# A cross-attention kernel: another beginning, a shorter root chain on GpSimd, and unread TensorE products in the first steps

## The chip, the cores and the metric

One core of one Trainium2 chip. The time is the device time of one execution in microseconds (us); before the change it is 326.39, the median of three runs (326.36 to 327.14). The engines are TensorE (PE; PEld is its loading of weights), VectorE (DVE), ScalarE (ACT), GpSimd (POOL) and SyncE (SP), which issues the DMAs. Each has its own queue of instructions and works it in order; they wait for one another through semaphores.

## The reference

128 batches of 64 queries and 64 keys of width 128, in float32; 16 heads of 8.

```python
def _ada_ln(x, c, W_ss, b_ss):
    h = (x - mean(x)) / sqrt(var(x) + 1e-5)
    scale, bias = split(silu(c) @ W_ss + b_ss, 2)
    return (1 + scale)[:, None, :] * h + bias[:, None, :]
xq, xkv = _ada_ln(x, cond, Wss_q, bss_q), _ada_ln(ctx, cond, Wss_kv, bss_kv)
q = xq @ Wq + bq                       # (128, 64, 16, 8)
k, v = split(xkv @ Wkv + bkv, 2)
attn = softmax(q k^T / sqrt(8))        # per head
out = x + (attn @ v) @ Wp + bp
```

## The kernel before, in words

The batches are taken in 16 groups of 8 (512 rows of x and of ctx each). A group passes through three stages that overlap in a pipeline of 20 steps, t = -3 to 16 (`steps`, line 226; the flags of line 230 say which stage a step has):

- preparation of group t+2: transposes of the normalised rows (`XN`) on TensorE, scaling with `ada` to `xT` and `cT` (`scaled`), products to q, k and v, bias added by VectorE (`biased`). q and k are then split into three bf16 parts: first part on ScalarE, residual on GpSimd (`rest`, line 393), second part on ScalarE, third on GpSimd (`last_part`, line 401). VectorE spreads the k parts to a layout by heads (`spread`, `kspread`, line 693, two copies per part), and SP copies q and k parts to the stacks `QS` and `KS` with twelve DMAs per group;
- maxima of group t: scores with rows as queries (`scores_q`, line 836) and their maxima on VectorE (`maximum`, line 700); the negated maxima go through GpSimd, a TensorE transpose (line 901) and a ScalarE copy (`nmaxT`, line 519) to extra rows of `QS`, which meet rows of ones in `KS`;
- attention of groups t-1 and t-2: scores again with the maximum subtracted (`T`, line 808), exponential on ScalarE (line 467), product with the values (`O`, line 821), division on VectorE (`divide`, giving `ON`), transposes (line 948), bias (`OT`) and the product with Wp (line 973), whose copy by ScalarE (line 550) gets x and bp added on GpSimd.

Group t+3 is normalised: statistics on VectorE (`row_stats`, line 566; `mean_and_variance`, line 577), then 1/sqrt(var + eps) by Newton steps. Four small operations on VectorE make a first guess (`guess_link`), fourteen on GpSimd do three Newton steps and the shift (`root_links`, line 377), placed between its long operations. ScalarE applies root and shift (`normalise`, line 455). The steps are written out by hand; the order of the calls in each engine's `step` is the order of the work.

Ahead of the steps come the conditioning: silu of cond on ScalarE and VectorE, a transpose, four products with the Wss (line 785), `ada` on VectorE; bias columns made from bias rows by products with a one (line 793); reordered weights `wq_r` and `wk_r`; and `fb`, the biases with the part of `ada` folded in (line 651). VectorE also takes the statistics of groups 0 to 2 there and writes the ones of the value tiles `VB`. TensorE waits for `fb` before its first step. SP loads everything in the order of lines 270 to 291.

In the last four steps `occupied` issues products whose result nobody reads, in places where TensorE waits.

## Time and profile before

| | us |
|---|---|
| median of three runs | 326.39 |
| the profiled execution | 325.96 |
| its span | 324.2 |

```profile
PE 276.7 (85%) x4695; PEld 213.3 (66%) x4695; DVE 247.0 (76%) x708; ACT 196.5 (61%) x418; POOL 174.4 (54%) x354
## 2 busy tenths in 40 slices
PE   3546537487999999999999999999999998999994
PEld 2523223346686868686868686868686877888782
DVE  8556498677689898989898989898989777565111
ACT  1317432639296868686868686868686865343440
POOL 8336164637266666666666666666767563220211
PEclk9999987669699999999999999999999999999998
DMA  5713988949587978787969697969693949210111
GB/s 168 188 18 88 203 183 204 253 90 244 112 210 188 220 178 222 179 209 189 224 172 230 168 228 172 235 161 240 164 246 90 257 100 248 56 38 4 38 34 32
...
KS<-kspread SPq DMA_DIRECT2D x96, 256.0 KB, 4.5
QS<-parts SPq DMA_DIRECT2D x96, 128.0 KB, 4.4
C<-in_ctx_dram SPq DMA_DIRECT2D x16, 256.0 KB, 3.7
X<-in_x_dram SPq DMA_DIRECT2D x16, 256.0 KB, 4.2
```

The first line has each engine's busy time, its share of the span and its instructions. Below it the span is cut into 40 equal slices of 8.1 us; a digit is the busy share of the slice in tenths (9 is 90% or more). PEclk is the clock that was granted to TensorE, in tenths of full speed; DMA is the mean busy share of the 16 DMA engines, GB/s what they moved. The last lines are DMA issues: their number, KB each, and the median us from issue to landing.

### The profile page before, as it was taken

The page shows a single profiled execution, that of the slowest core. Times are in us where ns is not written, and L with a number is a line of the kernel's source. Part 1 is how long each engine was busy: PE and PEld are TensorE (multiplying, and loading weights), DVE is VectorE, ACT ScalarE, POOL GpSimd, SP SyncE. Part 2 cuts the span into 40 slices and gives each one's busy share as a digit, 9 for nine tenths or more (in the row PEclk, how much of TensorE's full clock was granted, in tenths as well). Part 3 has the DMA queues.
Part 4 walks back from the last instruction along what each step waited for, and adds up shares of the span by engine and source line. Part 5 has one row for each costly group of instructions (what it writes and reads, how often), then busy time and mean ns, then how long its engine had stood idle before and what let it go on. Part 6 is the DMA issues. An engine that isn't in the chain of part 4 may idle for free.

```text
span 324.2 us, 11954 instructions
## 1 busy us (share of the span) xinstructions
PE 276.7 (85%) x4695; PEld 213.3 (66%) x4695; DVE 247.0 (76%) x708; ACT 196.5 (61%) x418; POOL 174.4 (54%) x354
## 2 busy tenths in 40 slices
PE   3546537487999999999999999999999998999994
PEld 2523223346686868686868686868686877888782
DVE  8556498677689898989898989898989777565111
ACT  1317432639296868686868686868686865343440
POOL 8336164637266666666666666666767563220211
PEclk9999987669699999999999999999999999999998
DMA  5713988949587978787969697969693949210111
GB/s 168 188 18 88 203 183 204 253 90 244 112 210 188 220 178 222 179 209 189 224 172 230 168 228 172 235 161 240 164 246 90 257 100 248 56 38 4 38 34 32
DMA packets 56431, 52.55 MB, mean 162 GB/s; under 512 B 6196, under 2 KB 43960, under 8 KB 56376
## 3 DMA queue, kind: packets, MB, share of 16 engines
q1 hardware_dynamic: 56376, 51.79, 66.4%
q8 instruction: 37, 0.61, 0.9%
q14 instruction: 18, 0.15, 0.2%
HBM read 9.05 MB, written 4.19 MB: 41 GB/s over the span
## 4 chain that ended last, share of the span: by engine, by line
PE 34%; DVE 31%; issue 14%; ACT 14%; POOL 3%; DMA 1%; POOLq 0%; DVEq 0%; ACTq 0%
PE O L821 8%; DVE bstat L566 8%; DVE nmax L700 6%; ACT XN L455 5%; ACT VB L487 4%; DVE kspread L693 4%; PE T L808 4%; PE bankA L932 4%; PE bankC L885 4%; PE bankC L909 3%; PE S L836 3%; DVE qk L681 3%; DVE meanvar L577 2%; ACT E L467 2%; PE bankA L917 2%
## 5 line engine op out<-in xcount | busy, mean ns | idle before, releaser
L700 DVE TENSOR_REDUCE nmax<-S 128x8 f32<-128x512 f32 x128 | 87.2, 686 | 20.8 <-PE S L836 19.7
L467 ACT ACTIVATE E<-T 128x512 f32<-128x512 f32 x128 | 75.8, 593 | 39.3 <-PE T L808 30.5
L821 PE MATMUL O<-VB,E 128*64 128x18 f32 x2048 | 81.5, 212 | 2.4 <-DVE ON L712 2.2
L821 PEld LDWEIGHTS O<-VB,E 128*64 128x64 f32 x2048 | 71.1, 138 | 18.2 <-issue 15.0
L808 PE MATMUL T<-QS,KS 100*128 100x64 bf16 x1024 | 51.6, 195 | 3.7 <-ACT E L467 3.7
L836 PE MATMUL S<-KS,QS 96*64 96x128 bf16 x1024 | 52.3, 228 | 2.5 <-DVE nmax L700 2.5
L393 POOL TENSOR_TENSOR qk_res<-qk,parts 128x512 f32<-128x512 f32 x32 | 37.1, 1159 | 29.4 <-ACT parts L475 29.4
L836 PEld LDWEIGHTS S<-KS,QS 96*64 96x64 bf16 x1024 | 34.7, 112 | 24.5 <-issue 18.1
L808 PEld LDWEIGHTS T<-QS,KS 100*128 100x128 bf16 x1024 | 39.1, 98 | 10.8 <-ACT E L467 5.2
L475 ACT ACTIVATE parts<-qk 128x512 bf16<-128x512 f32 x32 | 20.1, 627 | 42.0 <-DVE qk L681 42.0
L693 DVE COPY kspread<-parts 64x512 bf16<-64x512 bf16 x96 | 41.2, 429 | 5.7 <-POOL parts L401 2.2
L885 PE MATMUL bankC<-ident,XN 128*128 128x128 f32 x128 | 24.2, 320 | 19.3 <-DVE cT L672 11.3
L401 POOL TENSOR_TENSOR parts<-qk_res,parts 128x512 bf16<-128x512 f32 x32 | 38.2, 1199 | 0.0
L455 ACT ACTIVATE XN<-C,shift,rstd 128x128 f32<-128x128 f32 x64 | 26.2, 482 | 18.2 <-POOL shift L377 18.1
L435 POOL TENSOR_TENSOR Y<-YP,XB 128x512 f32<-128x512 f32 x16 | 20.4, 1275 | 29.3 <-ACT YP L550 29.3
L885 PEld LDWEIGHTS bankC<-ident,XN 128*128 128x128 f32 x128 | 16.0, 160 | 23.0 <-issue 11.4
L426 POOL TENSOR_TENSOR nmax_b<-nmax,unit 128x64 bf16<-128x64 f32 x16 | 5.1, 320 | 47.5 <-DVE nmax L700 47.5
L487 ACT ACTIVATE VB<-bankA 64x256 f32<-64x256 f32 x64 | 25.4, 398 | 5.7 <-PE bankA L932 5.1
L455 ACT ACTIVATE XN<-X,shift,rstd 128x128 f32<-128x128 f32 x64 | 26.2, 481 | 1.9 <-PE bankC L885 1.9
L909 PE MATMUL bankC<-cT,wk_r 128*128 128x512 f32 x32 | 22.3, 786 | 4.4 <-DVE xT L672 4.4
L480 ACT ACTIVATE parts<-qk_res 128x512 bf16<-128x512 f32 x32 | 20.0, 625 | 2.4 <-POOL qk_res L393 2.4
L441 POOL TENSOR_TENSOR XB<-X,bp_all 128x512 f32<-128x512 f32 x16 | 20.3, 1270 | 0.9
(89 smaller groups left out, 363.4 us busy)
## 6 DMA issues: line engine op xcount, KB each, us to landing
KS<-kspread SPq DMA_DIRECT2D x96, 256.0 KB, 4.5
QS<-parts SPq DMA_DIRECT2D x96, 128.0 KB, 4.4
C<-in_ctx_dram SPq DMA_DIRECT2D x16, 256.0 KB, 3.7
X<-in_x_dram SPq DMA_DIRECT2D x16, 256.0 KB, 4.2
out_dram<-Y SPq DMA_DIRECT2D x16, 256.0 KB, 2.8
QS<-nmaxT SPq DMA_DIRECT2D x16, 32.0 KB
KS<-head_ones SPq DMA_DIRECT2D x16, 16.0 KB
wss<-in_L_xcond_Wss_q_dram SPq DMA_DIRECT2D x1, 128.0 KB
```

The costliest lines, as they stand in the source:

```text
L393: nc.gpsimd.tensor_tensor(qk_res[:, i, :], qk[:, i, :], parts[:, i, 0, :], ALU.subtract).then_inc(res_ready[i], 1)
L401: nc.gpsimd.tensor_tensor(parts[:, i, 2, :], qk_res[:, i, :], parts[:, i, 1, :], ALU.subtract).then_inc(lo_ready[i], 1)
L455: ins = nc.scalar.activation(XN[:, n0 + n, :], inputs[:, ring, n, :], ACT.Identity, bias=shift[:, ring, n0 + n:n0 + n + 1], scale=rstd[:, ...
L467: nc.scalar.activation(E[:, j % 2, :], T_ps[j % 2][:, :], ACT.Exp, scale=SCALE).then_inc(exp_done[j], 1)
L487: ins = nc.scalar.activation(v_dst[64 * h2:64 * h2 + 64, :, b, :, h2 * HC:h2 * HC + DH], v_src[64 * b:64 * b + 64, :, :, h2, :], ACT.Copy)
L693: ins = nc.vector.tensor_copy(kspread[p, part, :, h2, :], by_batch(parts[p, 1, part, :]))
L700: nc.vector.tensor_reduce(nmax[:, :, j, :].rearrange("p h n -> p n h"), S_ps[j % 2][:, :].rearrange("p (n h k) -> p n h k", n=NP, h=2), AX ...
L808: ins = nc.tensor.matmul(T_ps[j % 2][:, b * L:(b + 1) * L], KS[ring][0:AROWS, j, b, :], QS[ring][0:AROWS, j, b * L:(b + 1) * L], start=Tru ...
L821: ins = nc.tensor.matmul(O_ps[half][64 * b:64 * b + 64, at:at + VC], E[:, j % 2, (2 * n + b) * L:(2 * n + b + 1) * L], VB[ring][:, 2 * n + ...
L836: ins = nc.tensor.matmul(S_ps[j % 2][64 * b:64 * b + 64, n * 2 * L:(n + 1) * 2 * L], QS[ring][0:SROWS, j, c:c + L], KS[ring][0:SROWS, j, 2 ...
L885: ins = nc.tensor.transpose(C_ps[:, n * P:(n + 1) * P], XN[:, n0 + n, :], ident[:, :])
L909: nc.tensor.matmul(C_ps[:, :], wk_r[:, :], cT[:, :], start=True, stop=True).then_inc(k_done, 1)
```

## The change

It rewrites what stands ahead of the steps and the order of the work in steps -3 to 0, and it replaces the root chain in all steps.

- The bias columns come as columns by five DMAs of single elements (`col_bss`, `col_b`); their products, rows and copies go. C and X of group 1 are loaded ahead of `col_b`, Wp and bp at the end of the loads, and the rows of ones for `KS` with one DMA per ring place instead of four.
- `ada` is made as soon as its products are there, ahead of the weight copies; of the statistics of group 2 the ctx half follows `fb`, the x half stands in step -2. TensorE no longer waits for `fb` before its first step, but before the first q.
- The root is two small operations on GpSimd (var + eps, -mean), a power with -0.5, and the shift. In a steady step they stand together between the residuals and the last parts; the guess on VectorE goes. GpSimd writes the ones of `VB`.
- `cT` has two places. In steps -2 and -1 the transposes and the scaling of the next group's ctx stand within the step, `xT` goes through the bank T0, k doesn't wait for `xT`, the copies of the third k part are put off to the next step, and in step -1 ScalarE normalises between the parts.
- The products of `occupied` read the identity, repeated four times; it is called ahead of the steps (6 and 4 products), in steps -3 to 1 (up to 4 at a time), in step 0 also ahead of each `scores_q` (2), and in the last four steps as before.
- The columns of `nmax_b` are in another order, to fit the ones.

```diff
-        cT = sb("cT", [P, COLS])
+        cT = sb("cT", [P, 2, COLS])
...
-            sp.dma_start(row_bss[:, 0, :], bss_q.unsqueeze(0)).then_inc(ss_in, 16)
-            sp.dma_start(row_bss[:, 1, :], bss_kv.unsqueeze(0)).then_inc(ss_in, 16)
-            sp.dma_start(wp[:, :], Wp).then_inc(w_in, 16)
+            sp.dma_start(col_bss[:, 0:2], bss_q.rearrange("(a h) -> h a", a=2),
+                         allow_slow_non_contiguous=True).then_inc(bias_in, 16)
+            sp.dma_start(col_bss[:, 2:4], bss_kv.rearrange("(a h) -> h a", a=2),
+                         allow_slow_non_contiguous=True).then_inc(bias_in, 16)
             sp.dma_start(wq[:, :], Wq).then_inc(w_in, 16)
             sp.dma_start(wkv[:, :], Wkv).then_inc(w_in, 16)
-            sp.dma_start(row_bq[:, :], bq.unsqueeze(0)).then_inc(w_in, 16)
-            sp.dma_start(row_bkv[:, :], bkv.unsqueeze(0)).then_inc(w_in, 16)
-            for g in range(1, RING):
+            sp.dma_start(C[:, 1], c_g[1]).then_inc(c_first[1], 16)
+            sp.dma_start(X[:, 1], x_g[1]).then_inc(x_first[1], 16)
+            sp.dma_start(col_b[:, 0:1], bq.rearrange("(hp r o) -> r hp o", r=R, o=1),
+                         allow_slow_non_contiguous=True).then_inc(col_in, 16)
+            sp.dma_start(col_b[:, 1:2], bkv[0:H].rearrange("(hp r o) -> r hp o", r=R, o=1),
+                         allow_slow_non_contiguous=True).then_inc(col_in, 16)
+            sp.dma_start(col_b[:, 2:3], bkv[H:2 * H].unsqueeze(1),
+                         allow_slow_non_contiguous=True).then_inc(col_in, 16)
+            for g in range(2, RING):
                 sp.dma_start(C[:, g], c_g[g]).then_inc(c_first[g], 16)
                 sp.dma_start(X[:, g], x_g[g]).then_inc(x_first[g], 16)
+            sp.dma_start(wp[:, :], Wp).then_inc(wp_in, 16)
             sp.dma_start(bp_all[:, :], bp.partition_broadcast(P)).then_inc(bp_in, 16)
-
-            sp.wait_ge(ones_ready, 2)
+            sp.wait_ge(ones_ready, 1)
...
-                for r in range(4):
-                    sp.dma_start(KS[i][SROWS + r:SROWS + r + 1, :, :, :],
-                                 head_ones[64 * (r % 2):64 * (r % 2) + HP, :, :, :]).then_inc(kones_in, 16)
+                sp.dma_start(KS[i][SROWS:AROWS, :, :, :],
+                             head_ones[2 * HP:6 * HP, :, :, :]).then_inc(kones_in, 16)
...
+            def root_links(g):
+
+                r = g % RING
+                pool.wait_ge(meanvar_ready, g + 1)
+                nc.gpsimd.tensor_tensor(var_eps[:, :], meanvar[:, r, :, 1], eps_all[:, :], ALU.add).then_inc(root[0], 1)
+                nc.gpsimd.tensor_tensor(minus_mean[:, :], meanvar[:, r, :, 0], minus_one[:, :],
+                                        ALU.mult).then_inc(root[1], 1)
+                pool.wait_ge(root[0], g + 1)
+                nc.gpsimd.tensor_tensor(rstd[:, r, :], var_eps[:, :], minus_half[:, :], ALU.pow).then_inc(root[2], 1)
+                pool.wait_ge(root[1], g + 1)
+                pool.wait_ge(root[2], g + 1)
+                nc.gpsimd.tensor_tensor(shift[:, r, :], minus_mean[:, :], rstd[:, r, :], ALU.mult).then_inc(root[3], 1)
 
             nc.gpsimd.memset(kspread[:, :, :, :, :].bitcast(fp32), 0.0).then_inc(kspread_zero, 1)
-            for v in VB:
+            def clear_values(i):
+
+                v = VB[i]
                 nc.gpsimd.memset(v[:, :, :, :], 0.0).then_inc(vb_zero, 1)
-            root_links(0, (1, 0), 0, LINKS)
-            root_links(1, (2, 1), 0, LINKS)
-            pool.wait_ge(bp_in, 16)
+                pool.wait_ge(vb_zero, i + 1)
+                nc.gpsimd.memset(v[0:64, :, :, DH:HC], 1.0).then_inc(vb_ready, 1)
+                pool.wait_ge(vb_ready, 2 * i + 1)
+                nc.gpsimd.memset(v[64:128, :, :, HC + DH:VC], 1.0).then_inc(vb_ready, 1)
+                pool.wait_ge(vb_ready, 2 * i + 2)
+
+            clear_values(0)
+            clear_values(1)
+            root_links(0)
+            clear_values(2)
+            root_links(1)
+            clear_values(3)
...
+                if norm and maxima:
+                    root_links(t + 3)
...
+                if t == -2:
+                    root_links(2)
...
+                if t == -1:
+                    normalised_c()
...
+                if t == -1:
+                    normalised_x()
...
-            nc.vector.memset(ones_row[:, :], 1.0).then_inc(ones_ready, 1)
-            nc.vector.memset(head_ones[:, :, :, :].bitcast(fp32), 0.0).then_inc(cond_dve, 1)
-            dve.wait_ge(cond_dve, 1)
-            nc.vector.memset(head_ones[0:HP, :, 0, :], 1.0)
-            nc.vector.memset(head_ones[64:64 + HP, :, 1, :], 1.0).then_inc(ones_ready, 1)
+            for h2 in range(2):
+                nc.vector.memset(head_ones[32 * h2:32 * h2 + 32, :, h2, :], 1.0)
+                ins = nc.vector.memset(head_ones[32 * h2:32 * h2 + 32, :, 1 - h2, :], 0.0)
+            ins.then_inc(ones_ready, 1)
...
+            dve.wait_ge(bias_in, 16 * 2)
+            nc.vector.tensor_scalar(col_bss[:, 0:4:2], col_bss[:, 0:4:2], 1.0, None, ALU.add).then_inc(bss_ready, 1)
+            dve.wait_ge(bss_ready, 1)
+            dve.wait_ge(ada_done, 1)
+            nc.vector.tensor_tensor(ada[:, :, :], C_ps[:, :].rearrange("p (a b) -> p a b", a=4),
+                                    col_bss[:, :].unsqueeze(2).to_broadcast([P, 4, B]),
+                                    ALU.add).then_inc(ada_ready, 1)
...
+            def group_stats(g, inputs, n0):
                 for half in range(2):
-                    row_stats(g, g, C, c_in, NP, half)
-                for half in range(2):
-                    row_stats(g, g, X, x_in, 0, half)
-                await_row_stats(g)
-                mean_and_variance(g)
+                    row_stats(g, g, inputs, None, n0, half)
+
+            group_stats(1, C, NP)
+            group_stats(1, X, 0)
+            await_row_stats(1)
+            mean_and_variance(1)
             dve.wait_ge(fb_done, 1)
+            dve.wait_ge(col_in, 16 * 3)
             nc.vector.tensor_tensor(fb[:, :, :], A_ps[:, 0:3 * B].rearrange("p (a b) -> p a b", a=3),
-                                    col_bias[:, 4:7].unsqueeze(2).to_broadcast([P, 3, B]),
+                                    col_b[:, :].unsqueeze(2).to_broadcast([P, 3, B]),
                                     ALU.add).then_inc(fb_ready, 1)
-            for i in range(GUESS):
-                guess_link(1, (2, 1), i)
             dve.wait_ge(fb_ready, 1)
             dve.wait_ge(ada_ready, 1)
+            group_stats(2, C, NP)
...
-            for v in VB:
-                nc.vector.memset(v[0:64, :, :, DH:HC], 1.0)
-                ins = nc.vector.memset(v[64:128, :, :, HC + DH:VC], 1.0)
-            ins.then_inc(vb_ready, 1)
...
+                if t == -2:
+                    row_stats(2, 2, X, x_in, 0, 0)
+                    row_stats(2, 2, X, x_in, 0, 1)
+                    await_row_stats(2)
+                if prep:
+                    scaled(t + 2, C_ps if early else T_ps[0], xT[:, :], 0, xT_done, q_done, 1, xT_ready)
...
-                guess_links(0, 1)
-                guess_links(2)
-                guess_links(3)
                 if prep:
                     biased(C_ps, 1, k_done, k_ready)
+                if t in (-1, 0):
+                    spread(2, lo_ready, t + 1)
                 maximum_of_slot(1)
-                if prep:
+                if prep and not maxima:
+                    spread(0, hi_ready, t + 2)
                     biased(A_ps, 0, q_done, q_ready)
-                    spread(0, hi_ready)
+                    scaled(t + 3, C_ps, cT[:, (t + 1) % 2, :], 2, cT_done, v_done, 2, cT_ready)
+                elif prep:
+                    biased(A_ps, 0, q_done, q_ready)
+                    spread(0, hi_ready, t + 2)
                 maximum_of_slot(2)
...
-                    spread(1, mid_ready)
+                    spread(1, mid_ready, t + 2)
...
-                if prep:
-                    spread(2, lo_ready)
+                if prep and maxima:
+                    spread(2, lo_ready, t + 2)
...
-                if norm:
-                    scaled(t + 3, C_ps, cT, 2, cT_done, v_done, cT_ready)
-                if load or (prep and not maxima and since(t, -1)):
+                if norm and (t == -3 or maxima):
+                    scaled(t + 3, C_ps, cT[:, (t + 1) % 2, :], 2, cT_done, v_done, 2, cT_ready)
+                if load or t == -1:
...
+            def occupied(t, matmuls):
+
+                if t >= GROUPS:
+                    pe.wait_ge(max_done[HP - 2], GROUPS)
+                    bank = S_ps[0]
+                elif t >= GROUPS - 2:
+                    pe.wait_ge(ot_ready, t - 2)
+                    bank = C_ps
+                else:
+                    bank = O_ps[1]
+                for i in range(matmuls):
+                    nc.tensor.matmul(bank[:, :], ident_b[:, :],
+                                     ident_b[:, :].unsqueeze(1).to_broadcast([P, 4, P]), start=True, stop=True)
...
+            occupied(-4, 6)
...
+            occupied(-4, 4)
...
-            rows = [row_bss[:, a // 2, a % 2 * H:(a % 2 + 1) * H] for a in range(4)]
-            rows += [row_bq_r[:, :], row_bk_r[:, :], row_bkv[:, H:2 * H]]
-            for a, row in enumerate(rows):
-                ins = nc.tensor.matmul(A_ps[:, B + a:B + a + 1], row, ones_row[:, 0:1], start=True, stop=True)
-            ins.then_inc(bias_done, 1)
...
+                    if t == 0:
+                        occupied(t, 2)
...
                 if prep:
+                    if not early:
+                        occupied(t, 3)
                     pe.wait_ge(xn_ready, t + 3)
-                    pe.wait_ge(cT_ready, t + 3)
-                    transposed(0, xT_done)
+                    if early:
+                        pe.wait_ge(cT_ready, t + 3)
+                    transposed(C_ps if early else T_ps[0], 0, xT_done)
...
+                if prep and not maxima:
+                    occupied(t, 4)
+                    pe.wait_ge(cn_ready, t + 4)
+                    pe.wait_ge(k_ready, t + 3)
+                    transposed(C_ps, NP, cT_done)
...
+                    if not maxima:
+                        occupied(t, 3)
...
-                if norm:
+                if norm and (t == -3 or maxima):
+                    if t < 2:
+                        occupied(t, 4)
...
+                    if t == 2:
+                        pe.wait_ge(wp_in, 16)
...
```

## Rows read from the trace of the kernel before

**Rows 1.** Order of time, beginning: start, us, engine, line, operation, tiles, count, [idle before].

```profile
6.02 2.04 PE L785 MATMUL bankC<-silT,wss 128*128 128x128 f32 x8 [0.57 <-DMA row_bss<-in_L_xcond_bss_kv_dram]
...
6.64 0.64 DVE L577 BATCH_NORM_AGGREGATE meanvar<-bstat 128x2 f32<-128x6 f32 x8
...
12.14 1.65 ACT L455 ACTIVATE XN<-C,shift,rstd 128x128 f32<-128x128 f32 x4 [9.33 <-POOL shift L377]
...
16.13 0.86 DVE L566 BATCH_NORM_STATS2 bstat<-X 128x6 f32<-128x128 f32 x4
...
18.16 1.12 PE L885 MATMUL bankC<-ident,XN 128*128 128x128 f32 x4 [3.38 <-DVE fb L651]
...
20.35 0.69 DVE L672 TENSOR_TENSOR cT<-bankC,ada 128x512 f32<-128x512 f32 x1
```

**Rows 2.** Order of time, steps -2 to 0.

```profile
22.31 0.69 DVE L672 TENSOR_TENSOR xT<-bankC,ada 128x512 f32<-128x512 f32 x1 [1.27 <-PE bankC L885]
...
23.15 2.04 PE L909 MATMUL bankC<-cT,wk_r 128*128 128x512 f32 x2 [0.88 <-DVE xT L672]
...
28.84 1.99 DVE L693 COPY kspread<-parts 64x512 bf16<-64x512 bf16 x2 [0.51 <-ACT parts L480]
...
48.35 0.69 DVE L672 TENSOR_TENSOR xT<-bankC,ada 128x512 f32<-128x512 f32 x1
```

**Rows 3.** Order of time, step 0 and the start of step 1.

```profile
54.86 1.16 POOL L393 TENSOR_TENSOR qk_res<-qk,parts 128x512 f32<-128x512 f32 x1 [0.49 <-ACT parts L475]
...
56.88 1.61 ACT L487 ACTIVATE VB<-bankA 64x256 f32<-64x256 f32 x4 [0.20 <-PE bankA L932]
...
59.57 0.20 POOL L377 TENSOR_TENSOR shift<-minus_mean,rstd 128x8 f32<-128x8 f32 x1
...
64.94 0.69 DVE L672 TENSOR_TENSOR xT<-bankC,ada 128x512 f32<-128x512 f32 x1
```

**Rows 4.** A stretch: PE, PEld, DVE, ACT, POOL busy, granted clock, DMA share, GB/s.

```profile
79.80:86.70 6.90, 6.32 (x48) 3.94 (x49) 5.09 (x24) 2.36 (x6) 0.92 (x3) 0.51 0.87 174
```

**Rows 5.** Order of time, TensorE in step 2 and in step 5.

```profile
87.43 0.65 PE L821 MATMUL O<-VB,E 128*64 128x18 f32 x16
...
91.65 1.14 PE L932 MATMUL bankA<-wkv,cT 128*128 128x128 f32 x8
...
132.73 1.09 PE L909 MATMUL bankC<-cT,wk_r 128*128 128x512 f32 x2 [0.15 <-DVE xT L672]
...
135.16 0.65 PE L821 MATMUL O<-VB,E 128*64 128x18 f32 x16
...
139.01 0.65 PE L821 MATMUL O<-VB,E 128*64 128x18 f32 x16 [0.23 <-DVE ON L712]
...
139.83 1.14 PE L932 MATMUL bankA<-wkv,cT 128*128 128x128 f32 x8
```

**Rows 6.** Line 693 by itself (ns min/median/max), and order of time, steps 2 and 13.

```profile
L693 DVE COPY kspread<-parts x96: 273/291/1267, 27.5 to 271.5; 64x512 bf16<-64x512 bf16 x96
...
89.71 1.15 POOL L393 TENSOR_TENSOR qk_res<-qk,parts 128x512 f32<-128x512 f32 x1 [1.13 <-ACT parts L475]
...
91.47 0.58 DVE L693 COPY kspread<-parts 64x512 bf16<-64x512 bf16 x2
...
94.12 0.59 DVE L693 COPY kspread<-parts 64x512 bf16<-64x512 bf16 x2
...
266.79 2.32 POOL L401 TENSOR_TENSOR parts<-qk_res,parts 128x512 bf16<-128x512 f32 x2
...
267.44 1.83 DVE L693 COPY kspread<-parts 64x512 bf16<-64x512 bf16 x2
```

**Rows 7.** Order of time, the copy of nmaxT in steps 2, 3 and 13.

```profile
82.04 0.28 ACT L519 ACTIVATE nmaxT<-bankA 128x128 bf16<-128x128 bf16 x1 [1.23 <-PE bankA L901]
...
99.65 0.28 ACT L519 ACTIVATE nmaxT<-bankA 128x128 bf16<-128x128 bf16 x1
...
260.18 0.28 ACT L519 ACTIVATE nmaxT<-bankA 128x128 bf16<-128x128 bf16 x1
```

More of the change, by code:

```diff
@@ L75, in cross_attention_kernel @@
     AROWS = SROWS + 4
[L76 to L79 removed]
+    LINKS = 4
     RING = 4
@@ L236, in since @@
             return t >= n
-        def chain(g):
-            return (0, 1, 1)[g] + 1 if not since(g, 3) else g
         def attended(t, slot):
```

208 lines of the change are left out of this document (61 added, 147 removed).

## The prediction

> **What bounds the kernel now.** I read the page first, its 40 slices above all: TensorE is 90% busy or more only from the eleventh slice on (81 us), the slices before are thin on every engine, and the PEclk row has sixes and sevens among them. So there are three stretches: the beginning (to the first scores, 49 us), steps 0 to 2 (to 99 us), and steps 3 to 12 in a fixed rhythm.
>
> Beginning: the first normalised ctx tile is ready at 13.8 us [rows 1], but TensorE transposes it only at 18.16, behind `fb`, which VectorE gets to late because statistics of groups 1 and 2 stand ahead of it; the scaling of that tile (`cT`) then starts at 20.35, behind VectorE's ones for VB [rows 1]. From `xT` of group 0 to that of group 2 (22.31, 48.35) there are two steps of 13.0 us [rows 2], a serial chain: transpose, scale, product, bias, split, copy.
>
> Step 0: the root chain on GpSimd is what ScalarE waits for. `shift` ends at 59.77, VB's copies at 58.49, the x residual at 56.02 [rows 3]. In steps 1 and 2 the clock is at the lower level in part: 0.51 of full speed in 79.80:86.70 [rows 4]. The two k products take 2.04 us at 23.15 and 1.09 in step 5 [rows 2, 5]; I read the first as the lower level too, though the record has 1.00 there, since it holds nothing before its first change.
>
> Rhythm: ten steps in 260.18 - 99.65 = 160.53 us, 16.05 each; step 2 takes 17.61 [rows 7]. From the fifth O product group to the V product TensorE takes 139.83 - 135.16 = 4.67 us, with a stop of 0.23 on VectorE's ON; in step 2, where the cold start made TensorE late, 91.65 - 87.43 = 4.22 [rows 5]. So VectorE holds TensorE up by 0.45 in each of these steps, once.
>
> **The change part by part.** *Steady steps.* Four small VectorE operations go (first guess of the root), and the fourteen small ones on GpSimd become four, one of them a power. VectorE then runs its first half at least 0.5 us earlier, and the 4.67 becomes 4.22 as in step 2. What follows (V copies, normalisation, transposes) hangs on TensorE and ScalarE and moves along. Ten steps by 0.45: -4.5. The cost that the trace doesn't show is P, one GpSimd power on 128x8. Below: a small multiply, 0.20 [rows 3]. Above: all that lies between the end of the x residual and the end of `shift` in step 0, 59.77 - 56.02 = 3.75 [rows 3]. I take 0.5, near the multiply, since it is the same traffic with more arithmetic; the three others of the chain are 0.2 each. Where it lies: the x residual ends at 89.71 + 1.15 = 90.86 in step 2, then come the four root operations (about 0.6 + P) and only then the two last parts, 1.16 each [rows 5, 6]. VectorE's k copies of the third part stand at 94.12 and can wait for the k last part, 92.6 + P, without loss up to P = 1.5, and to about 2 with the idle time ahead of the last maximum.
>
> *The beginning.* `fb` and the bias columns come by DMA instead of seven products of a row with a one (14 instructions), two row copies and two column operations; the statistics of group 2, the root for two groups and VB's ones leave VectorE's path. VectorE's new order: `meanvar` of group 0 ends at 7.28 [rows 1], `ada` at about 8.9 (its products end at 6.02 + 2.04 = 8.06 [rows 1]), two weight copies (9.3), eight statistics and eight aggregates of group 1 (2 by 0.86 and 0.64 [rows 1]; 11.7), `fb` (12.2), ctx statistics of group 2 (13.0), then `cT`. XN of ctx can be ready by 7.3 + 1.2 + P + 1.65 = 10.7, and the fillers ahead of its transposes (4, 0.2 to 0.4 each) hold TensorE to 11.5 or so. So `cT` at 13.1 instead of 20.35, and `xT` of group 0 at 14.5 instead of 22.31. What the trace has no row for is the strided bias loads: 256 elements of four bytes each. Below 0, since they are wanted at 7.3 and 12; above, as long as bp_all's, 2 us late, which would move all by 2. I take +0.4.
>
> *Steps -2 and -1.* The third k copies are put off a step, `cT` of the next group is scaled inside the step, and k no longer waits for `xT`. VectorE and what it waits for, step -2: xT 0.7, aggregates 0.6, bias k 0.7, split 0.65, first copies 1.6, bias q 0.7, cT 0.7, second copies 1.9, gaps 0.6: 8 us. The copies are this dear because they stand still beside GpSimd's long operations: a pair takes 1.99 at 28.84, while one copy's median is 0.29 [rows 2, 6]. Step -1: xT 0.7, bias k 0.7, third copies 0.6, first 1.9, bias q 0.7, split 0.65, XN of ctx 1.65, transposes 0.7, cT 0.7, second copies 1.9, statistics 1.7: 12 us. So `xT` of group 2 at 14.5 + 20 + 0.5 = 35.0 instead of 48.35: -13.3. DMA queues behind this: by the page's table of issues a group's stacks are 6 of 256 KB and 6 of 128 KB, 2.3 MB, some 10 us at the 230 GB/s of its best slices, and the groups are still 8 to 12 apart; this cover is thin.
>
> *Step 0.* Without the root chain XN starts when VB's copies end: 59.77 - 58.49 = -1.3. k is issued before `xT` is scaled, and at the higher clock k, q and the transposes give 0.95 + 0.5 + 0.4, of which the sixteen fillers between the scores take back some 0.5. I take -3.2 in all (16.6 between the two `xT` becomes 13.4) [rows 2, 3], so -16.5 at `xT` of group 3.
>
> *Steps 1 and 2.* Four fillers stand at the end of each of steps 0 and 1, ahead of the ctx transposes, where TensorE waits anyway. I expect step 1 to start at the lower clock still, as it did, since TensorE's gaps behind the transposes stay (-0.5 from the guess operations), and step 2 at the higher one: 17.6 to 15.6, -2.0.
>
> *The end.* The fillers of the last four steps read a repeated identity instead of a q part; same number, same width: 0. The nmax layout, 4 loads of ones instead of 16 (SP is free sooner), Wp's own semaphore: 0; they are far from what waits.
>
> Sum: -(16.5 + 0.5 + 2.0 + 4.5) = -23.5 against the profiled execution, 325.96 (span 324.2 and 1.8 around it). The median, 326.39, is 0.4 above that; I take the difference off it: 302.9, forecast 303.
>
> **The rivals.** *Collision.* If P is close to a multiply, below 0.3, GpSimd starts the k last part at 91.6, inside VectorE's second copies at 91.47 (0.58 for the pair) [rows 6]. Step 13 shows that: without any root work the last parts start at 266.79, the copies at 267.44, and the pair takes 1.83 [rows 6]. TensorE's ON transposes then wait about 0.55 longer, and the 0.45 is gone in each rhythm step: +5.4, 308. For it: the margin is a tenth of a us. Against: a power should not be as cheap as a multiply.
>
> *Clock.* The fillers are too few or badly placed, and step 2 starts at the lower level too, steps -2 to 0 as well: 2.0 back in step 2 and about 2 more before: 307. For it: 79.80:86.70 is at the lower level although TensorE is busy 6.32 of its 6.90 us [rows 4], so it is decided by the idle time ahead of it. Against: 0.9 of filler falls into just that idle time. If steps 1 and 2 are both at the higher level, 301.
>
> *First power.* GpSimd pauses at its first power. Up to 2.4 us are hidden (XN ready at 10.7, wanted by 12.4 at the latest, and P in it); a pause of 3.75, the upper bound of P, costs 1.5 to 2, 305. By the Trainium skill, GPSIMD Engine Reference, Instruction dispatch, the first call of a freshly loaded kernel costs about 6 us more, with nothing to see in the profile; by that the sum would be 307. No run here shows it; the trace of before has no power.
>
> *Slow power, the other side.* If P is above 2 in every step, the third copies wait and each of 15 root chains pays P - 2. The change is eaten when that is 23.5/15 = 1.6, so from P = 3.6; at P = 5 the time is 303 + 45 = 348. Place: GpSimd, between the x residual and the k last part. For it: arithmetic on GpSimd is done in steps, 512 columns cost 1.15 where 8 cost 0.20. Against: eight columns are few.
>
> **How the numbers follow.** Forecast with its own range 299 to 306: 0.52. Collision 0.14 (308), clock 0.17 (307), first power 0.10 (305 to 307), slow power but still faster 0.02, slow power and slower 0.04; nothing of what is left is below 299 but a better overlap in the beginning, 0.01. The range takes in the first four but the upper edge: 298.5 to 309. Faster by over 0.3% (1 us, what a measurement of this kernel can tell from none): 0.95; within it 0.01; slower 0.04.
>
> **What would show it.** In the profile of after: `cT` of group 0 near 13.1; `xT` of groups 0 and 2 near 14.5 to 15 and 35, of group 3 near 48.5; nmaxT copies of steps 3 to 13 15.6 apart; the O-to-V stretch 4.2 without a wait for ON; the power's duration 0.3 to 1.5; second copies 0.58 a pair, not above 1; clock of step 2 at the higher level. I am wrong if the steady steps stay at 16.05 or above, if the power takes over 2 us, or if the strided loads end later than 9 us.

## The result, and where the time went in the profile after

The median of four runs is 314.47 us (314.29 to 315.91), that of the kernel before beside them 326.76: a ratio of 0.964 (0.961 to 0.967). The forecast was 303.0, its range 298.5 to 309: the sign is right, the gain half of what was forecast (12.3 instead of 23.5). The profiled execution took 314.62 (span 312.8), 11.34 less than 325.96. From here on a median is over all executions of a kernel, a ratio leaves out those in a slower state (so that the two don't always match), and steps and rows come from the one execution that was profiled.

Busy times and slices of the page of after, laid out as those shown of before:

```profile
PE 279.1 (89%) x4742; PEld 212.8 (68%) x4742; DVE 239.5 (77%) x637; ACT 196.6 (63%) x418; POOL 166.4 (53%) x217
...
PEclk9998798558999999999999999999999999999999
DMA  6759999892797979897979797979795959110111
```

PEclk has two fives, slices 8 and 9 (55 to 70 us): step 1. The DMA row has 9999 in slices 4 to 7 where before had 3988, and a K stack takes 5.1 us from issue to landing at the median instead of 4.5. VectorE has 71 instructions fewer and GpSimd 137.

Order of time in after, start and duration first. The scalings of groups 0, 2 and 3 on VectorE (`cT` of group 0 first), the nmaxT copies of steps 1 to 3 and 13 on ScalarE; then the line of the power by itself (ns min/median/max):

```profile
12.41 0.67 DVE L632 TENSOR_TENSOR cT<-bankC,ada 128x512 f32<-128x512 f32 x1
13.89 0.69 DVE L632 TENSOR_TENSOR xT<-T,ada 128x512 f32<-128x512 f32 x1
...
37.36 0.69 DVE L632 TENSOR_TENSOR xT<-T,ada 128x512 f32<-128x512 f32 x1 [0.93 <-PE T L848]
...
52.81 0.69 DVE L632 TENSOR_TENSOR xT<-bankC,ada 128x512 f32<-128x512 f32 x1
...
52.09 0.28 ACT L509 ACTIVATE nmaxT<-bankA 128x128 bf16<-128x128 bf16 x1 [2.37 <-PE bankA L867]
74.50 0.28 ACT L509 ACTIVATE nmaxT<-bankA 128x128 bf16<-128x128 bf16 x1 [0.62 <-PE bankA L867]
90.71 0.28 ACT L509 ACTIVATE nmaxT<-bankA 128x128 bf16<-128x128 bf16 x1
...
248.75 0.28 ACT L509 ACTIVATE nmaxT<-bankA 128x128 bf16<-128x128 bf16 x1
```

```profile
L354 POOL TENSOR_TENSOR rstd<-var_eps,minus_half x16: 1644/1647/1719, 7.8 to 240.3; 128x8 f32<-128x8 f32 x16
```

Against [rows 1, 2, 3, 7] these rows give the whole account:

| stretch | before | after | measured | forecast |
|---|---|---|---|---|
| to `xT` of group 2 | 48.35 | 37.36 | -11.0 | -13.3 |
| step 0, `xT` to `xT` | 16.59 | 15.45 | -1.1 | -3.2 |
| from there to the nmaxT copy of step 1 | -0.22 | -0.72 | -0.5 | 0 |
| step 1, nmaxT to nmaxT | 17.32 | 22.41 | **+5.1** | -0.5 |
| step 2 | 17.61 | 16.21 | -1.4 | -2.0 |
| ten steady steps | 160.53 | 158.04 | -2.5 | -4.5 |

(-11.0 - 1.1 - 0.5 + 5.1 - 1.4 - 2.5 = -11.4. A step goes from its nmaxT copy to the next; that of step 1 of before is this one:)

```profile
64.72 0.28 ACT L519 ACTIVATE nmaxT<-bankA 128x128 bf16<-128x128 bf16 x1 [1.73 <-PE bankA L901]
```

At the end of step 0 after is 12.6 us ahead; step 1 gives 5.1 of it back.

Step 1 of after by stretches (PE, PEld, DVE, ACT, POOL busy, granted clock, DMA share, GB/s), then TensorE in order of time:

```profile
48.00:52.00 4.00, 1.33 (x12) 0.93 (x11) 3.92 (x10) 1.72 (x5) 2.07 (x4) 1.00 1.10 214
52.00:56.00 4.00, 2.76 (x19) 1.13 (x18) 2.86 (x16) 0.28 (x1) 0.52 (x1) 0.57 1.09 229
...
60.00:64.00 4.00, 4.00 (x59) 3.87 (x57) 2.19 (x5) 2.72 (x5) 3.86 (x6) 0.50 0.83 209
```

```profile
59.66 1.03 PE L781 MATMUL T<-QS,KS 100*128 100x64 bf16 x16 [0.81 <-DMA QS<-nmaxT]
...
70.16 1.89 PE L753 MATMUL O<-ident_b 128*128 128x512 bf16 x4
```

TensorE was busy 1.33 of 4 us ahead of the fall and stays at the lower level (0.50, 1.2 GHz) while it is busy 4.00 of 4.00. The T products wait for nmaxT's transfer, issued at 52.39 and over 7 us under way, while the DMA share is 1.09 to 56 us and 0.86 in the four behind. The four unread products at 70.16 last 1.89 us at this level, on the path.

### The profile page after: what moved, and what is told of

The parts are those of the page before. It is cut to its first block, busy times and chain, and to the rows that moved or that the text cites. A ratio compares the mean times of both kernels' runs of the same rounds, so it can differ in the third digit from the quotient of the medians.

```text
span 312.8 us, 11811 instructions
## 1 busy us (share of the span) xinstructions
PE 279.1 (89%) x4742; PEld 212.8 (68%) x4742; DVE 239.5 (77%) x637; ACT 196.6 (63%) x418; POOL 166.4 (53%) x217
## 3 DMA queue, kind: packets, MB, share of 16 engines
HBM read 9.05 MB, written 4.19 MB: 42 GB/s over the span
## 4 chain that ended last, share of the span: by engine, by line
PE 36%; DVE 19%; POOL 18%; issue 12%; ACT 6%; DMA 6%; SPq 1%; POOLq 1%; DVEq 0%; ACTq 0%
PE O L794 9%; POOL rstd L354 7%; DVE bstat L561 6%; PE T L781 5%; PE S L811 5%; PE bankC L876 4%; POOL parts L392 4%; POOL qk_res L384 4%; PE bankA L886 4%; DVE xT L632 3%; DMA QS<-parts 3%; DVE cT L632 2%; ACT parts L462 2%; DVE nmax L660 2%; ACT XN L442 2%
## 5 line engine op out<-in xcount | busy, mean ns | idle before, releaser
L660 DVE TENSOR_REDUCE nmax<-S 128x8 f32<-128x512 f32 x128 | 86.2, 685 | 20.5 <-PE S L811 19.3
L794 PE MATMUL O<-VB,E 128*64 128x18 f32 x2048 | 82.4, 213 | 0.1
L794 PEld LDWEIGHTS O<-VB,E 128*64 128x64 f32 x2048 | 72.3, 140 | 14.3 <-issue 11.2
L653 DVE COPY kspread<-parts 64x512 bf16<-64x512 bf16 x96 | 44.0, 459 | 14.5 <-POOL parts L392 4.0
L781 PEld LDWEIGHTS T<-QS,KS 100*128 100x128 bf16 x1024 | 39.9, 99 | 10.3 <-ACT E L454 3.5
L392 POOL TENSOR_TENSOR parts<-qk_res,parts 128x512 bf16<-128x512 f32 x32 | 36.6, 1163 | 1.9 <-DMA QS<-parts 1.1
L848 PE MATMUL bankC<-ident,XN 128*128 128x128 f32 x116 | 19.2, 291 | 12.1 <-ACT XN L442 7.9
L354 POOL TENSOR_TENSOR rstd<-var_eps,minus_half 128x8 f32<-128x8 f32 x16 | 26.4, 1653 | 0.0
L848 PEld LDWEIGHTS bankC<-ident,XN 128*128 128x128 f32 x116 | 13.0, 146 | 16.0 <-ACT XN L442 12.2
L876 PE MATMUL bankC<-cT,wk_r 128*128 128x512 f32 x32 | 18.4, 657 | 5.5 <-DVE xT L632 5.5
```

Source lines behind the costliest of these rows:

```text
L354: nc.gpsimd.tensor_tensor(rstd[:, r, :], var_eps[:, :], minus_half[:, :], ALU.pow).then_inc(root[2], 1)
L392: nc.gpsimd.tensor_tensor(parts[:, i, 2, :], qk_res[:, i, :], parts[:, i, 1, :], ALU.subtract).then_inc(lo_ready[i], 1)
L653: ins = nc.vector.tensor_copy(kspread[p, part, :, h2, :], by_batch(parts[p, 1, part, :]))
L660: nc.vector.tensor_reduce(nmax[:, :, j, :].rearrange("p h n -> p n h"), S_ps[j % 2][:, :].rearrange("p (n h k) -> p n h k", n=NP, h=2), AX ...
L781: ins = nc.tensor.matmul(T_ps[j % 2][:, b * L:(b + 1) * L], KS[ring][0:AROWS, j, b, :], QS[ring][0:AROWS, j, b * L:(b + 1) * L], start=Tru ...
L794: ins = nc.tensor.matmul(O_ps[half][64 * b:64 * b + 64, at:at + VC], E[:, j % 2, (2 * n + b) * L:(2 * n + b + 1) * L], VB[ring][:, 2 * n + ...
```

## The experiments

Each is the changed kernel with the edit shown (shortened), but e4, which starts from the kernel before. "Step 1" is from nmaxT copy to nmaxT copy in the profiled execution, 22.41 in after.

**e1: the clock of step 1.**

```diff
+ elif t == 1: occupied(t, 8)   # ahead of the x transposes
+ if t == 1: occupied(t, 4)     # ahead of the k products
- if t >= GROUPS - 2:
+ if t >= GROUPS - 2 or t == 1: # occupied(t, 8) ahead of the first T products
```

> The changed kernel with more unread products, in step 1 alone: 8 ahead of the x transposes, 4 ahead of k, 8 ahead of the first T. Clock theory: step 1 takes 22.4 us (nmaxT at 52.09 and 74.50) because TensorE's clock falls at 52.6 and comes back only at 72.5; with its idle places of step 1 filled it stays at the higher level, step 1 takes 16 to 17.5 and the kernel 5 us less, 309.5. DMA rival: what holds step 1 is the nmaxT copy, on its way 7.2 us behind the stacks (T starts at 59.66), and the fillers do nothing or cost a little: 314 to 315, with T still near 59.6.

Measured: 310.05 us, ratio 0.952 (0.946 to 0.958). Step 1 in e1, stretches and then TensorE's order of time:

```profile
60.00:64.00 4.00, 4.00 (x94) 3.57 (x91) 3.03 (x4) 3.56 (x8) 3.64 (x4) 1.00 1.08 238
```

```profile
59.85 0.64 PE L781 MATMUL T<-QS,KS 100*128 100x64 bf16 x16 [1.22 <-DMA QS<-nmaxT]
```

In 60:64 TensorE does 94 instructions instead of 59. Step 1 lasts 18.65, 3.8 us less, though the clock still falls in part towards its end (0.84 in 64:68, 0.73 in 68:72). The profiled execution took 312.45 (the others 309.18 to 310.36); step 13 lasts 16.63 in it instead of 15.35, with PEclk at 7 there. But T starts no earlier (59.85 against 59.66), held by the transfer: a second bound beneath the first.

**e2: the rows of ones out of the way.** Each ring place's ones are sent at the end of steps -2 to 1, behind the stacks.

```diff
- for i in range(RING): sp.dma_start(KS[i][SROWS:AROWS, ...], ...).then_inc(kones_in, 16)
+ # at the end of each of steps -2 to 1:
+ sp.dma_start(KS[t + 2][SROWS:AROWS, ...], ...).then_inc(kones_ring[t + 2], 16)
```

> The changed kernel, but the rows of ones for KS are loaded one ring place at a time at the end of steps -2 to 1 instead of all four ahead of the steps. Queue theory: these loads run on few of the 16 DMA engines (23 to 33 GB/s from 14 to 20 us), the first stacks queue behind them there (113 GB/s at a share of 0.99 in 20:24 against 225 later), and so VectorE's and ScalarE's waits for the first group's stacks in step -1 (3.46 and 5.28 us). Without them 20:24 moves 200 GB/s or more, xT of group 2 comes at 35 to 35.5 instead of 37.36, the kernel takes 1 to 2.5 us less. Rival: the stacks themselves need the time (2.3 MB a group), 20:24 stays near 110 GB/s and xT of group 2 near 37.4.

Measured: 319.16, ratio 0.979 (0.973 to 0.985), where 1 to 2.5 us of gain were expected; the profiled execution took 316.21. The DMA in 14:20 and 20:24, first after, then e2, and e2's first T products in order of time:

```profile
14.00:20.00 6.00, 3.92 (x17) 1.70 (x16) 4.13 (x14) 3.76 (x10) 2.37 (x4) 1.00 0.27 28
20.00:24.00 4.00, 2.94 (x18) 1.82 (x18) 3.34 (x5) 2.99 (x7) 3.56 (x4) 1.00 0.99 113
```

```profile
20.00:24.00 4.00, 2.94 (x18) 1.81 (x18) 3.33 (x5) 2.99 (x7) 3.57 (x4) 1.00 0.96 229
```

```profile
64.38 1.04 PE L781 MATMUL T<-QS,KS 100*128 100x64 bf16 x16 [7.80 <-DMA QS<-nmaxT]
```

After's four transfers of ones move 28 GB/s at a share of 0.27, that is, on four of the sixteen engines, and the first stacks share the engines with their tail: 113 GB/s where e2 has 229. Without them `xT` of group 2 comes at 33.70 instead of 37.36. (By the Trainium skill, DMA: Bandwidth & Descriptors, section Why a DMA increments its semaphore by 16 and not by 1, the slowest dimension of the access patterns sets how many engines a transfer is spread over; a destination of 4 partitions gets 4. The share of 0.27 agrees.) Yet all of it is lost. Step 0 lasts 16.84 instead of 15.45, a transfer of ones, issued at 48.34, now stands right ahead of nmaxT's, which is under way for 14.6 us instead of 7.2, TensorE waits 7.80 us for it, the clock falls, and step 1 lasts 27.02.

**e3: the price of the power.** GpSimd multiplies where it would take the power; the kernel leaves out the root.

```diff
- nc.gpsimd.tensor_tensor(rstd..., var_eps, minus_half, ALU.pow)
+ nc.gpsimd.tensor_tensor(rstd..., var_eps, minus_half, ALU.mult)
```

> The changed kernel with a multiply in the place of the power, so the root is wrong and with it the output; everything else is the same work. It takes P from 1.65 to 0.2. Cover theory (P costs about 0.2 a steady step, since the third k copies collide with the last parts: a pair takes 1.53): steady step 15.6 instead of 15.77, step 0 1.5 us shorter, kernel 3 to 4 us less. Collision rival, as in the prediction: with P of 0.2 the k last part starts inside VectorE's second copies, the pair takes 1.5 to 1.8, the steady step is 16.1 or more and the kernel is slower by 1 to 4 us.

Measured: 313.48, ratio 0.962 (0.958 to 0.966). The operation's median is 203 ns instead of 1647. Steady steps last 15.61 instead of 15.77 and step 0 13.98 instead of 15.45; step 1 takes 1.4 back (23.81), so that only 1.0 of the 3 to 4 us expected is left. A steady step in after, where the third copies meet the last parts:

```profile
115.71 2.28 POOL L392 TENSOR_TENSOR parts<-qk_res,parts 128x512 bf16<-128x512 f32 x2
...
116.90 1.53 DVE L653 COPY kspread<-parts 64x512 bf16<-64x512 bf16 x2 [0.19 <-POOL parts L392]
118.47 0.69 DVE L728 TENSOR_TENSOR OT<-bankC,fb 128x512 f32<-128x512 f32 x1
```

and in e3:

```profile
129.86 0.58 DVE L653 COPY kspread<-parts 64x512 bf16<-64x512 bf16 x2
130.16 2.42 POOL L392 TENSOR_TENSOR parts<-qk_res,parts 128x512 bf16<-128x512 f32 x2
...
132.40 0.63 DVE L653 COPY kspread<-parts 64x512 bf16<-64x512 bf16 x2
```

In after the third pair takes 1.53 instead of 0.63, and TensorE's k products wait 0.32 at 123.38, for `xT`, which is late behind it.

With P at 0.20 the last parts do start inside the second copies, as the *collision* rival had it, but that pair stays at 0.58 and the step at 15.61: the rival falls under its own condition.

**e4: the new root alone.** The kernel before with the four-operation root at its new place.

```diff
- guess_links(...); root_links(t + 3, ..., start, stop)   # 4 on VectorE, 14 on GpSimd
+ rest(1); rest(0); root_links(t + 3); last_part(1); last_part(0)
```

> The kernel before with the new root chain alone (three chains ahead of the steps, one per step behind the residuals; no guess on VectorE). If the two parts of the change add up: steady steps 15.77 instead of 16.05, ten of them -2.5, and step 0 about -1.0, with P in the beginning adding up to 2: 322 to 324. Rival: the steady gain needs the rest of the change or its phase, and the steps stay at 16.05: 326 or more.

Measured: 322.96, ratio 0.989 (0.985 to 0.994), as expected. The ten steady steps last 15.77 each, 157.68 in sum; after has nine like them and one of 16.08 (169.59 to 185.67), for which no cause was found. So all that after gains in them is the root chain, and none of it the order of the beginning.

**e5: nmaxT ahead in the queue.** e1, and in step 1 the second and third parts of the stacks of group 2 behind nmaxT's transfer.

```diff
+ if t == 1:
+     for part in (1, 2): k_stack(part, t - 1, ring - 1); q_stack(part, t - 1, ring - 1)
- for part in range(3): ...
+ for part in (0,) if t == 0 else range(3): ...
```

> The fill of step 1 as in e1_fill_step1 (310.05 us), and in SyncE's queue the second and third parts of group 2's stacks are issued behind nmaxT's transfer of step 1 instead of ahead of it; no work is left out. Theory (in step 1 the first T product waits 7.2 us from nmaxT's copy for its transfer because the stacks ahead of it fill the DMA engines): T starts about 57 instead of 59.9, step 1 lasts about 16 instead of 18.65, 307 to 308 us. Rival A (what ends step 1 is the TensorE work behind it, the transfer only fills a wait that comes anyway): unchanged, 310. Rival B (the deferred parts are themselves late for the S products of step 2): step 1 shorter and step 2 longer by the same, 310 or more.

Measured: 311.95 (309.27 to 316.10), ratio 0.951 (0.945 to 0.958). In the profiled execution, 313.51, step 1 lasts 16.08, and step 2 19.30 instead of 16.2. The first T products of step 2 in e5 (its nmaxT copies are at 53.10, 69.18 and 88.48):

```profile
76.41 0.41 PE L782 MATMUL T<-QS,KS 100*128 100x64 bf16 x8 [2.07 <-DMA QS<-nmaxT]
```

The theory of step 1 holds, for it is now within 0.3 of a steady step; rival B holds for the total. The queue is as long as it was, and the wait stands in step 2, where the clock falls in part too (0.75 and 0.82 in 76:80 and 80:84).

**e6: the ones early, from ScalarE's queue.**

```diff
+ act.wait_ge(ones_ready, 1)
+ for i in range(RING): act.dma_start(KS[i][SROWS:AROWS, ...], ...)   # behind the exponential
```

> The changed kernel with its four transfers of the rows of ones issued from ScalarE's queue right behind the exponential of the condition (about 5 us) instead of from SyncE's queue behind the first loads; nothing is left out. Theory (their tail at 20 to 33 GB/s from 14 to 20 us on four of the DMA engines is what holds up the stacks of steps -2 and -1): xT of group 2 goes from 37.36 to about 34 (33.7 with the ones put behind the stacks), without the 27 us step 1 that e2_ones_late paid; 311 to 312 us. Rival (the four engines then delay the first weights and inputs): cT of group 0 later than 12.41 by 1 us or more and nothing gained, 314 or more.

Measured: 316.76, ratio 0.967 (0.963 to 0.971). Waits in the first 24 us of e6 (engine, line, waited for: us in total, times, longest):

```profile
DVE wq_r L604 <- DMA wkv<-in_L_xcond_Wkv_dram: 4.2, 1, 4.2
PEld bankC L763 <- DMA wss<-in_L_xcond_Wss_kv_dram: 4.0, 1, 4.0
```

The rival holds: the weights come late behind the ones, and `xT` of group 0 comes at 23.71 instead of 13.89. Behind that, the steps are shorter (step -1 10.7 instead of 14.4, step 1 17.30, step 2 15.60). Starting 9.8 us later costs 2.3 us in the median (of 314.81 to 321.82), and 0.2 in the profiled execution, 314.81. The early start of after was largely spent in waits.

**e7: OT ahead of the third copies.**

```diff
- if prep and maxima: spread(2, lo_ready, t + 2)
  ... OT addition ...
+ if prep and maxima: spread(2, lo_ready, t + 2)
```

> The changed kernel with VectorE's OT addition ahead of its third pair of copies instead of behind it; nothing is left out. Theory (in a steady step the third copies collide with GpSimd's last parts, 1.53 us a pair, and everything VectorE does behind them, OT, maxima, cT, is late): OT runs in the time of the last parts' start, the pair of copies after it; if OT as a float32 operation isn't held up by GpSimd, steady steps go from 15.77 to 15.6, 1.7 us in all, 312.8. Rival (whatever VectorE does beside the last parts is held up, the pair as well): 15.77 stays, 314.5; or the spread copies come late to ScalarE's k and q additions, over 315.

Measured: 311.55 (308.18 to 313.41), ratio 0.946 (0.942 to 0.950). The profiled execution took 313.41: step 1 lasts 22.33, as in after, and the swap shows in the steady steps, all ten of 15.60 to 15.62, 1.9 us less in sum. That the median fell by more isn't shown to be the swap's: the executions of 308.18 and 310.27 had a mean clock of 0.969 and 0.967 where this one had 0.949. GpSimd's last parts, and VectorE beside them:

```profile
100.52 2.28 POOL L392 TENSOR_TENSOR parts<-qk_res,parts 128x512 bf16<-128x512 f32 x2
```

```profile
102.10 0.69 DVE L726 TENSOR_TENSOR OT<-bankC,fb 128x512 f32<-128x512 f32 x1 [0.59 <-PE bankC L924]
102.71 0.58 DVE L653 COPY kspread<-parts 64x512 bf16<-64x512 bf16 x2
```

OT reads PSUM (`bankC`) and runs at its usual 0.69 beside GpSimd; the bf16 copies run behind it at 0.58. So a power of 1.65 us costs a steady step nothing against a multiply (15.61 in e3 too), if the copies keep clear of what it pushes back.

**e8: e1, e5, e6 and e7 together.**

> The edits of e1, e5, e6 and e7 together: step 1 filled, parts of group 2's stacks behind nmaxT's transfer, the ones from ScalarE's queue, OT ahead of the third copies. Nothing is left out. If the three lost terms of the forecast are the clock of step 1, the DMA cover of steps -2 to 1 and the collision of the power, this gives back the first two: xT of group 2 about 34, step 1 about 16, so 304 to 306 us, and 302 to 304 if the swap helps as well. If the DMA bound only moves from step to step (as in e2), step 1 stays at 18 to 19 us and it ends at 307 to 309.

Measured: 317.78 (314.96 to 320.95), ratio 0.969 (0.964 to 0.974). The profiled execution took 320.95. With the ones from ScalarE's queue it starts as late as e6 (the nmaxT copy of step 1 at 58.36 instead of 52.09). Step 1 is 16.08 and the steady steps 15.61, but step 2 is 24.55: in e8, TensorE waits 2.8 us for nmaxT's transfer there, the DMA share is 1.10 to 1.14, and the clock falls to the lower level:

```profile
80.00:84.00 4.00, 1.59 (x26) 1.46 (x27) 1.04 (x3) 0.94 (x2) 3.29 (x5) 0.59 1.11 197
```

It is step 1 of after, one step on. Both expectations missed: the second, 307 to 309, had the backlog move, but without the clock falling behind the wait, and neither counted the late start that e6, run beside it, shows.

**e9: e1 and e7.**

> The changed kernel with e1's fill of step 1 and e7's swap (OT ahead of the third copies) and nothing else; nothing is left out. Theory (the clock of step 1 and the collision of the power are separate losses, one in step 1, one in the ten steady steps): the sum, 310.05 - 1.65 = 308.4 us, with step 1 at 18.6 and steady steps at 15.61. Rival (filling step 1 costs a fall of the clock later, as in step 13 of e1, whatever the steps between are like): 309.5 or more, with a step after the third that lasts over 16.3.

Measured: 308.64 (307.91 to 309.06), ratio 0.945 (0.942 to 0.948): the expected sum (310.05 - 1.65 = 308.4) within 0.3. Step 1 17.72, step 2 16.12, steady 15.61, and the clock is at 1.00 all through step 1. The two losses are separate. Two of e7's four executions (308.18, 310.27) come near it without the unread products of e1; e9's four lie within 1.2 us. This version beats both kernels (0.945 of before, where after is 0.964).

**e10: ones row by row.**

```diff
- sp.dma_start(KS[i][SROWS:AROWS, :, :, :], head_ones[2 * HP:6 * HP, :, :, :])
+ for a in range(4): sp.dma_start(KS[i][SROWS + a:SROWS + a + 1, :, :, :], head_ones[(2 + a) * HP:(3 + a) * HP, :, :, :])
```

> The changed kernel with each of the four transfers of the rows of ones (4 partitions each) put as four transfers of one partition, 16 in all, at the same place in SyncE's queue; nothing is left out. Theory (a transfer into 4 partitions is spread over 4 of the 16 engines, and one of a single partition by its eight slots over more): the tail at 20 to 33 GB/s from 14 to 20 us goes, xT of group 2 at 34 to 35 instead of 37.36; the stacks of steps -2 to 1 still fill the engines, so step 1 gets longer by part of it: 312 to 314. Rival (the same four engines, or one, carry them): the tail is there as before or longer, xT of group 2 at 37.4 or later and 314.5 or more.

Measured: 315.09, ratio 0.960 (0.950 to 0.970); one of its four runs took 310.64 and the others 315.02 to 315.31. SyncE's queue in e10:

```profile
11.37 11.07 SPq L284 DMA_DIRECT2D KS<-head_ones  x16
22.49 1.95 SPq L300 DMA_DIRECT2D KS<-kspread  x3
```

Sixteen issues take 11.07 us, 0.69 each, and the first stacks are issued at 22.49 instead of 19.01. `xT` of group 2 comes at 38.26; e7 and e9, whose beginning is that of after, have it at 38.37 and 38.47 where after has 37.36, so this is no difference. Neither story: the tail is gone, but the issues stand in its place. The profiled execution is the one of 310.64; its step 1 lasts 16.87 with the clock at 0.73 to 1.00. The others are 4.5 us longer at a mean clock of 0.952 to 0.956 against 0.970. That their step 1 fell on the other side of the clock, with identical code, is likely; no profile shows it.

**e11: e9 and e10.**

> e9 and e10 together; nothing is left out. If the ones by row free the engines, 306 to 308 us; if the traffic of the stacks is what bounds the time up to step 1 (share of the engines 0.99 and more), what steps -2 to 0 gain is given back in step 1 and it ends where e9 does, 308 to 309.

Measured: 308.62, ratio 0.944 (0.941 to 0.947), as e9. `xT` of group 2 is 0.6 earlier, step 1 0.6 shorter and step 2 1.1 longer.

**e12: without the new unread products** (those of the last four steps stay).

```diff
- for i in range(matmuls):
+ for i in range(matmuls if t >= GROUPS - 2 else 0):
```

> The changed kernel without its new unread products in the waits of steps -3 to 2; those of the last four steps stay. Nothing else is left out. Theory of the prediction (they buy the higher level of the clock in step 2, 17.6 to 15.6 us): step 2 at 17.6 or so and 316 to 317 us. Rival (the level rises by itself with the work of steps 2 and 3, and the unread products bring nothing while step 1 stays at the lower level): 314 to 315. A third: the fall of the clock moves to an earlier step, -1 or 0, and costs 2 to 5 us there: 317 to 320.

Measured: 313.42, ratio 0.958 (0.954 to 0.962). The page's clock of e12:

```profile
PEclk9996675557999999999999999999999999999998
```

TensorE is at the lower level from 44 to 74 us, 30 us instead of after's 20, and the time is 1.1 below after's, and below all three expectations. The unread products do raise the level in the beginning: without them the k products of group 0 take 1.91 us (at 14.00) instead of 1.02, though the profile's clock has nines in both there. But only 0.9 us of that is left at the nmaxT copy of step 1 (52.98), and behind it the kernel is faster without them: step 1 20.88 instead of 22.41, step 2 15.70 instead of 16.21. On balance the products of the change cost about 1 us, most of it at the end of step 1 (1.89 at 70.16).

## Why the prediction was wrong, step by step

**The start.** "`cT` at 13.1", "`xT` of group 0 at 14.5": measured 12.41 and 13.89. Right; VectorE's order held, the strided bias loads held up nothing, and the first power took 1.66 us at 7.80 with no pause. The rival *first power* falls. By the Trainium skill, GPSIMD Engine Reference, Instruction dispatch, the first call of a freshly loaded kernel costs about 6 us more. This trace shows nothing of the kind; but the power is a TENSOR_TENSOR like the addition ahead of it at 7.47, so it need not be a case of that rule.

**Steps -2 and -1.** Forecast 8 us and 12 us: measured 9.05 and 14.42 (`xT` of group 1 at 22.94). The step that failed is "this cover is thin": I had counted 10 us of DMA for a group's stacks, found it thin, and put nothing into the sum. Step -1 waits for the DMA. Waits of after in 20:35:

```profile
ACT parts L462 <- DMA QS<-parts: 5.3, 1, 5.3
...
DVE kspread L653 <- DMA KS<-kspread: 3.5, 1, 3.5
```

On the chain that ends in `xT` of group 2 a transfer to `QS` is under way from 22.24 on for 7.86 us; six unread products stand on it too, at 33.52 and 36.07, for 1.9 us.

I had also written that 4 loads of ones instead of 16 cost "0; they are far from what waits". They no longer are, since the stacks come at 19 us: e2 puts 3.7 us on them at `xT` of group 2, more than the whole miss of 2.4 there (which is itself good to about 1 us: the same beginning gave 38.4 in e7).

**Step 0.** "-3.2": measured -1.1. The term left out is P: in step 0 the power stands ahead of the last parts and the copies. With a multiply it lasts 13.98, against 13.4 forecast (e3); all other runs of the changed kernel but e2 have 15.4. So P is 1.5 of the miss of 2.1. The rest is in the sum itself: its terms, 1.3 + 0.95 + 0.5 + 0.4 - 0.5, make 2.65, and 3.2 was taken.

**Step 1**, the largest miss, 5.6 us. The step that failed is "I expect step 1 to start at the lower clock still, as it did": it did, but it was priced as no change, and the wait for nmaxT's transfer, with which the clock fell, stood nowhere. Step 1 of before and of after, from nmaxT copy to nmaxT copy:

```profile
64.72:82.04 17.32, 14.11 (x207) 9.64 (x209) 12.40 (x39) 10.37 (x23) 9.29 (x21) 0.80 0.75 173
```

```profile
52.09:74.50 22.41, 20.06 (x213) 14.26 (x213) 11.84 (x35) 10.59 (x24) 8.93 (x12) 0.54 0.82 173
```

The mean granted clock is 0.80 and 0.54: before was at the lower level in part of the step, after in nearly all of it. e1 takes 3.8 of it away with nothing but unread products, e5 another 2.6 with an order of transfers. The second part only moves (step 2: +3.1). And 1.5 of the 5.6 goes without any change of the level, when the unread products go (e12). How much the level is worth can be seen in e10's profile: with TensorE's instructions of step 1 unchanged, a mean clock of 0.90 instead of 0.54 goes with 16.87 us instead of 22.41.

What bounds the time up to step 3 is, as I read it, the DMA traffic of the stacks: its share in after is 1.05 to 1.12 from 24 to 58 us at 219 to 229 GB/s, and with the start earlier the same bytes are wanted in less time. That e2, e5, e8 and e11 each won in one step and paid in a later one, and that e6 started 9.8 us later and ended 2.3 later, all fit. It is not shown by an experiment with less traffic, which was not run.

**Step 2.** "15.6" at the higher level: measured 16.21 at the higher level. The level is right, its cause is not: e12 has 15.70 and the higher level from 74 us on without any of the products I gave the -2.0 to.

**The steady steps.** "16.05 becomes 15.6": measured 15.77. Removing the wait for ON worked as said: from the fifth O product group to the V product, in after, 130.03 - 125.81 = 4.22 us without a wait, against [rows 5]:

```profile
125.81 0.65 PE L794 MATMUL O<-VB,E 128*64 128x18 f32 x16
...
130.03 1.14 PE L908 MATMUL bankA<-wkv,cT 128*128 128x128 f32 x8
```

The failed step is P = 0.5, "near the multiply". It is 1.65, above the "without loss up to P = 1.5". The threshold was about right and the value wrong; the price is 0.16 a step, and 1.9 over the ten with the one of 16.08, which e3 wins back with a multiply and e7 by another order. The *collision* rival had the mechanism (copies beside GpSimd's last parts) but with a short power and the second copies; with the short power of e3 it did not come, and it came with a long one and the third copies. (Which operations may collide: by the Trainium skill, SBUF — State Buffer, section SBUF: two separate sides, GpSimd and VectorE, in a mode that uses two ports or with two inputs from SBUF, hold one pair of ports in turn, each for a whole instruction. The copies' 1.53 in after against 0.58 in e7, and OT's 0.69 both clear of GpSimd in after and beside it in e7, agree.)

**The rivals.** *Clock* was the nearest, at 307 with a chance of 0.17: it named the mechanism and the fillers as too few or badly placed, but put the loss into step 2 and steps -2 to 0, at 4 us, where it fell into step 1, at 5.6 with the transfer. What the clock costs has a bound in before itself: two of its executions beside the experiments had a mean clock of 0.992 and 0.999 and took 325.81 and 324.39, most others 326.0 to 327.4 at 0.925 to 0.961; so the lower level costs before, as an estimate, 2.4 us in all, and the forecast gave the unread products 2.0 for step 2 alone and more in step 0. *Slow power* needed P above 2, and 3.6 to eat the change up. The range ended at 309 because the rivals were priced one at a time. Three losses came together: the clock (5.6 with the transfer behind it), the DMA cover (2.4), which stood in no rival, and P (1.5 in step 0, 1.9 in the rhythm).

Open is what decides TensorE's level in step 1. With unread products in its waits the mean clock of step 1 is 1.00 in e5, e8, e9 and e11 and 0.91 in e1. But without them it is 0.90 too in e6 and in the profiled execution of e10, where after has 0.54.

## What to carry to other kernels

When a change pulls a starved beginning forward, divide the bytes of the first steps by the bandwidth of the best slices, and hold the forecast against that earliest end of these steps; in e2, e5 and e8 another order of transfers only chose the step that paid. Put unread products only into waits of the stretch whose work follows at once, and see that the stretch falls to the lower level without them: here those of the change cost about 1 us, and twenty in step 1 brought 4.4 us in the median. Before a unit gets a new operation, measure one of it, and write down which operation of another engine it will push others onto.

## What the runs showed of the hardware

- A GpSimd power of 128x8 takes 1.65 us, a multiply of the same shape 0.20, and the first one of a run takes no more than the others.
- A transfer into 4 partitions runs at 28 GB/s on a quarter of the DMA engines, and while the last of four of them were under way, the transfers behind moved half of what they moved without it (113 GB/s against 229, e2).
- TensorE stayed at 1.2 GHz for 12 us in which it was busy throughout (60 to 72 us in after). In e12 it stayed there for 30 us in which it was busy for 25.6.
- Issuing a small transfer took 0.69 us in a row of sixteen (e10), so that splitting each of four transfers of 64 KB in four gained nothing: the issues took the time that the narrow spread had cost.
- A pair of VectorE's bf16 copies of 64x512 takes 0.58 us alone and 1.53 when it starts beside GpSimd's 128x512 operations; a pair that starts ahead of them stays at 0.58 (e3).
